# A state-space loop whose TensorE products are grouped by kind, with the gate bias as one bf16 product

## What was changed

Four things change. The gate bias times its multiplier is made once, ahead of the loop, split into three bf16 rows for all 2048 channels, written to DRAM and read back as a [3, 2048] tile; before, each group loaded its 256 values, multiplied them and split them in two fp32r rows. In a step one bf16 product of three rows of ones with it opens the gate's accumulation, in place of two fp32r products of one row that closed it. The order of TensorE's products within a step is new. The projection that a step began with stands at the end of the step before, and the transposes of y stand ahead of the mix.

```diff
-        bias_z = keep.sb("bias_z", [1, GF])
+        bz = keep.sb("bias_z", [3, DS], BF16)
+        ones = keep.sb("ones", [3, P], BF16)
+        bz_rows = nc.dram_tensor(name + "_bias_rows", (3, DS), BF16, kind="Internal").ap()
...
-        LOADS, PREP = 7, 13
+        LOADS, PREP = 6, 10
...
+                link(pool, s_bzc, m, nc.gpsimd.tensor_tensor(bzf[:, :], bzf[:, :], bzm[:, :], ALU.mult))
+                for q in range(3):
+                    link(pool, s_bzc, m, nc.gpsimd.tensor_copy(bz16[q][:, :], bzf[:, :]))
+                    if q < 2:
+                        link(pool, s_bzc, m, nc.gpsimd.tensor_tensor(bzf[:, :], bzf[:, :], bz16[q][:, :], ALU.subtract))
...
+                for q in range(3):
+                    sp.dma_start(bz_rows[q, :].rearrange("(c p) -> c p", p=P), bz16[q][:, :]).then_inc(s_bzw, 16)
+                sp.wait_ge(s_bzw, 3 * 16)
+                sp.dma_start(bz[:, :], bz_rows).then_inc(s_bz, 16)
...
+                def gate(it, n):
+
+                    slot, tt = steps[n][0], tile(n)
+                    for k in range(KD):
+                        product(nc, psZ[:, P:P + GF], [a[:, k, tt * P:(tt + 1) * P] for a in xT],
+                                [a[:, k, :] for a in wz[slot]], False, k == KD - 1)
+
                 def decays(it, n):
 
                     slot, tt = steps[n][0], tile(n)
+                    pe.wait_ge(s_zs, it * N + (n + 1))
                     pe.wait_ge(s_scan, it * N + (n + 1))
...
                     last.then_inc(s_a, 1)
-
-                def gate(it, n):
-
-                    (slot, b, c), mm, tt = steps[n], n // NC, tile(n)
+                    nc.tensor.matmul(psZ[:, P:P + GF], ones[:, :],
+                                     bz[:, bass.ds(it * (2 * GF) + n // (NB * NC) * GF, GF)], start=True, stop=False)
+
+                def scores(it, n):
+
+                    mm, c = n // NC, steps[n][2]
                     chunk = slice(c * P, (c + 1) * P)
                     if c == 0:
                         pe.wait_ge(s_ft, unit_at(it, mm + 1, 0))
-                    pe.wait_ge(s_zs, it * N + (n + 1))
-                    nc.tensor.matmul(psZ[:, 0:P], bT[mm % 2][:, chunk], cT[mm % 2][:, chunk], start=True, stop=True)
-                    for k in range(KD):
-                        product(nc, psZ[:, P:P + GF], [a[:, k, tt * P:(tt + 1) * P] for a in xT],
-                                [a[:, k, :] for a in wz[slot]], k == 0, False)
-                    nc.tensor.matmul(psZ[:, P:P + GF], ones[:, :], bz[slot][0][:, :], start=False, stop=False)
-                    nc.tensor.matmul(psZ[:, P:P + GF], ones[:, :], bz[slot][1][:, :], start=False, stop=True)\
+                    nc.tensor.matmul(psZ[:, 0:P], bT[mm % 2][:, chunk], cT[mm % 2][:, chunk], start=True, stop=True)\
                         .then_inc(s_z, 1)
...
                     project(0, 0, c, first=c == 0)
+                project(0, 1, 0)
                 def step(it, n):
-                    if there(it, n) and steps[n][2] < UNITS:
-                        project(it, n // NC + 1, steps[n][2])
                     if there(it, n):
                         decays(it, n)
-                    if there(it, n):
                         gate(it, n)
-                    if there(it, n):
+                        scores(it, n)
                         tokens(it, n)
+                    if there(it, n - 2):
+                        turn(it, n - 2)
                     if there(it, n - 1):
                         mix(it, n - 1)
                     if there(it, n - 3):
                         output(it, n - 3)
-                    if there(it, n - 2):
-                        turn(it, n - 2)
+                    if there(it, n + 1) and (n + 1) % NC < UNITS:
+                        project(it, (n + 1) // NC + 1, (n + 1) % NC)
```

More of the change, by code:

```diff
@@ L1686, in mamba @@
         mup_z = keep.sb("mup_z", [P, GF])
-        bias_z = keep.sb("bias_z", [1, GF])
-        wz, wx, wb, wo, bz = ([[keep.sb(f"{n}_{q}{j}", shape, F32R) for q in ("hi", "lo")] for j in range(2)]
-                              for n, shape in (("w_z", [P, KD, GF]), ("w_x", [P, KD, GF]), ("w_bc", [P, KD, 2 * S]),
-                                               ("w_o", [P, GK, D]), ("bias_z", [1, GF])))
-        LOADS, PREP = 7, 13
+        bz = keep.sb("bias_z", [3, DS], BF16)
+        ones = keep.sb("ones", [3, P], BF16)
+        bz_rows = nc.dram_tensor(name + "_bias_rows", (3, DS), BF16, kind="Internal").ap()
+        wz, wx, wb, wo = ([[keep.sb(f"{n}_{q}{j}", shape, F32R) for q in ("hi", "lo")] for j in range(2)]
+                          for n, shape in (("w_z", [P, KD, GF]), ("w_x", [P, KD, GF]), ("w_bc", [P, KD, 2 * S]),
+                                           ("w_o", [P, GK, D])))
+        LOADS, PREP = 6, 10
+        s_bz = keep.sem("bias_z")
         s_raw, s_prep, s_w, s_pool_passed = (keep.sem(n) for n in ("raw", "prep", "weights", "pool_passed"))
@@ L1699, in prepare @@
             if n == 1:
-                return nc.gpsimd.tensor_tensor(bias_z[:, :], bias_z[:, :], mup_z[0:1, :], ALU.mult)
-            if n == 2:
                 return nc.gpsimd.tensor_tensor(raw_o[:, :, :], raw_o[:, :, :],
                                                nw[:, bass.ds(g * GK, GK)].unsqueeze(2).to_broadcast([P, GK, D]), ALU.mult)
-            w = ((wz, raw_z), (wx, raw_x), (wb, raw_bc), (wo, raw_o), (bz, bias_z))[(n - 3) % 5]
+            w = ((wz, raw_z), (wx, raw_x), (wb, raw_bc), (wo, raw_o))[(n - 2) % 4]
             hi, lo, raw = w[0][slot][0], w[0][slot][1], w[1]
             every = (slice(None),) * len(raw.shape)
-            if n >= 8:
+            if n >= 6:
                 return nc.gpsimd.tensor_tensor(lo[every], raw[every], hi[every], ALU.subtract)
@@ L1718, in prep @@
                     pool.wait_ge(s_raw, count * (LOADS * 16) + LOADS * 16)
-                if n in (3, 8):
+                if n in (2, 6):
                     pool.wait_ge(s_prep, base + n)
-                if n == 2:
-                    wait_apart(pool, s_prep, base + 2, s_pool_passed)
+                if n == 1:
+                    wait_apart(pool, s_prep, base + 1, s_pool_passed)
                 prepare(pool, slot, g, n).then_inc(s_prep, 1)
@@ L1741, in load @@
                 .then_inc(s_raw, 16)
-            sp.dma_start(bias_z[:, :], b_in[one].rearrange("(o n) -> o n", o=1)).then_inc(s_raw, 16)
         def row(v, a, b):
@@ L1753, in mamba @@
             parts = s.sb("parts", [P, NT, 3 * H], BF16)
+            bzf, bzm = (s.sb(n, [DS // P, P]) for n in ("bias_z", "mup_z"))
+            bz16 = [s.sb(f"bias_z16_{q}", [DS // P, P], BF16) for q in range(3)]
+            s_bzl, s_bzc, s_bzw = (s.sem(n) for n in ("bias_z_loaded", "bias_z_chain", "bias_z_rows"))
             start = s.sb("start", [H, NT, P])
@@ L1766, in loads @@
                     sp.dma_start(dst[:, :], v_).then_inc(s_small, 16)
+                for src, dst in ((b_in, bzf), (mup, bzm)):
+                    sp.dma_start(dst[:, :], src[0:DS].rearrange("(c p) -> c p", p=P)).then_inc(s_bzl, 16)
                 with nc.allow_non_contiguous_dma(reason="parameters of one word a partition"):
@@ L1800, in constants, with bias_rows @@
                 nc.gpsimd.tensor_tensor(bib[:, :], bib[:, :], mub[:, :], ALU.mult).then_inc(s_pc, 1)
+                nc.gpsimd.memset(ones[:, :], 1.0)
+                pool.wait_ge(s_bzl, 2 * 16)
+                m = [0]
+                link(pool, s_bzc, m, nc.gpsimd.tensor_tensor(bzf[:, :], bzf[:, :], bzm[:, :], ALU.mult))
[3 more added lines that the diff above has]
+                        link(pool, s_bzc, m, nc.gpsimd.tensor_tensor(bzf[:, :], bzf[:, :], bz16[q][:, :], ALU.subtract))
+            def bias_rows(sp):
+                sp.wait_ge(s_bzc, 6)
+                for q in range(3):
+                    sp.dma_start(bz_rows[q, :].rearrange("(c p) -> c p", p=P), bz16[q][:, :]).then_inc(s_bzw, 16)
+                sp.wait_ge(s_bzw, 3 * 16)
+                sp.dma_start(bz[:, :], bz_rows).then_inc(s_bz, 16)
             with Stage(nc, name + "n") as n:
@@ L1805, in mamba @@
                                            v[:, :, :].rearrange("p t h -> p (t h)")),
-                          Extra(sync=loads, gpsimd=constants), Extra(sync=lambda sp: load(sp, 0)))
+                          Extra(sync=loads, gpsimd=constants), Extra(sync=lambda sp: load(sp, 0)), Extra(sync=bias_rows))
             psD = s.ps("D")
@@ L1916, in mamba @@
         with Stage(nc, name + "m") as s:
-            ones = s.sb("ones", [1, P], F32R)
             t0w, t0b = s.sb("tap_scale_x", [P, (G + 1) * GK]), s.sb("tap_bias_x", [P, (G + 1) * GK])
@@ L1988, in mamba @@
             block = s.block()
-            CARRY = {n + AHEAD: (1, 2 * n, min(2 * n + 2, PREP)) for n in range(7)}
-            CARRY.update({n + 20: (0, 2 * n, min(2 * n + 2, PREP)) for n in range(7)})
+            CARRY = {n + AHEAD: (1, 2 * n, 2 * n + 2) for n in range(PREP // 2)}
```

(14 more changed lines are left out.)

## The computation

```python
B, L, D_MODEL = (1, 128, 256)            # as written; the kernel runs it on 4 x 512 tokens
H, P, G, S = (32, 64, 8, 32)             # heads, head width, groups, state size
...
zxbcdt = (hidden_states @ W_in + b_in) * mup_vector
z = zxbcdt[..., :D_SSM]                  # the gate
xBC = zxbcdt[..., D_SSM:D_SSM + CONV_DIM]
dt = zxbcdt[..., D_SSM + CONV_DIM:]
...                                      # conv of 4 taps and silu on xBC; split into x, Bm, Cm
dt = jax.nn.softplus(dt + dt_bias)
a = jnp.exp(dt * -jnp.exp(A_log))
db = dt[..., None, None] * x[..., None] * Bh[:, :, :, None, :]
states = lax.associative_scan(combine, (a, db), axis=1)[1]
y = jnp.einsum('blhps,blhs->blhp', states, Ch) + D_param[None, None, :, None] * x
y = y.reshape(Bb, Ll, D_SSM) * jax.nn.silu(z)
yg = y.reshape(Bb, Ll, G, D_SSM // G)
var = jnp.mean(yg * yg, axis=-1, keepdims=True)
y = (yg * lax.rsqrt(var + EPS)).reshape(Bb, Ll, D_SSM) * norm_w
return y @ W_out + b_out
```

## The kernel as it stood

| | |
|---|---|
| time, median of 3 runs (lowest, highest) | 3250.17 us (3241.64, 3273.91) |
| the profiled execution: its own time, its span | 3270.26 us, 3268.5 us |
| granted TensorE clock over the span | 0.907 |
| TensorE busy (PE), weight loads (PEld) | 2900.7 us (89%), 2047.8 us (63%) |
| VectorE, GpSimd, ScalarE busy | 2081.8, 1498.8, 1306.7 us |
| instructions | 46,512 |

### Profiler output for the unedited kernel

The page is one execution under the profiler, slowest core; times in us unless marked ns, Lnnn a source line. Parts: engine busy times, 40 slices in busy tenths (PEclk is TensorE's granted clock), DMA queues, the critical chain, the costliest instruction groups (busy, mean ns, idle before and its releaser), DMA issues. The chain is left out here.

```text
span 3268.5 us, 46512 instructions
## 1 busy us (share of the span) xinstructions
PE 2900.7 (89%) x14488; PEld 2047.8 (63%) x14488; DVE 2081.8 (64%) x3606; ACT 1306.7 (40%) x2866; POOL 1498.8 (46%) x1589
## 2 busy tenths in 40 slices
PE   5996399999999999789939999987898885999998
PEld 2663267777777777546617888874444443788887
DVE  5223689888888898632254555565778875455554
ACT  2221245444444444412222222234878874222222
POOL 3332567777677787423331212104777774121210
PEclk7998679789888898789969999997999996999999
DMA  6113100000000000231121000000000001101000
GB/s 217 43 45 72 25 1 13 13 14 1 13 14 1 13 13 1 91 124 43 40 88 30 24 20 14 0 15 1 1 1 0 1 1 37 30 15 29 15 0 26
DMA packets 112898, 93.63 MB, mean 29 GB/s; under 512 B 58467, under 2 KB 99949, under 8 KB 112690
## 3 DMA queue, kind: packets, MB, share of 16 engines
q1 hardware_dynamic: 100978, 68.26, 7.1%
q0 software_dynamic: 7488, 18.63, 1.8%
q10 hardware_dynamic: 4224, 4.19, 0.4%
HBM read 76.37 MB, written 16.52 MB: 28 GB/s over the span
## 5 line engine op out<-in xcount | busy, mean ns | idle before, releaser
L1407 POOL TENSOR_TENSOR atm_probs_lo<-atm_probs,atm_probs_hi 128x512 fp32r<-128x512 f32 x256 | 330.8, 1307 | 115.4 <-ACT atm_probs_hi L1527 114.2
L534 ACT ACTIVATE f_e_h_hi<-f_e_h 128x512 fp32r<-128x512 f32 x192 | 121.4, 632 | 527.7 <-DVE f_e_h L626 527.7
L496 POOL TENSOR_TENSOR f_e_g_hi<-f_e_raw_g,zero 128x768 fp32r<-128x768 f32 x16 | 24.2, 1510 | 626.7 <-PE f6x_O L76 265.3
L2025 POOL TENSOR_TENSOR ssmm_mix<-ssmm_decay,ssmm_cb 128x512 f32<-128x512 f32 x128 | 178.9, 1398 | 225.6 <-DVE ssmm_decay L2280 165.5
L633 DVE TENSOR_TENSOR f_e_h_lo<-f_e_h,f_e_h_hi 128x512 fp32r<-128x512 f32 x192 | 159.1, 829 | 162.9 <-ACT f_e_h_hi L534 162.9
L2257 DVE SCALAR_TENSOR_TENSOR ssmm_conv<-ssmm_padded,ssm_conv_w_x,ssmm_conv 128x512 f32<-128x512 f32 x198 | 217.6, 1099 | 60.7 <-ACT ssmm_conv L2193 58.4
L1573 DVE TENSOR_REDUCE atm_row_max<-atm_S 128x1 f32<-128x512 f32 x256 | 170.7, 673 | 41.7 <-PE atm_S L1448 41.4
L1526 ACT ACTIVATE atm_probs<-atm_T 128x512 f32<-128x512 f32 x256 | 153.1, 598 | 83.7 <-PE atm_T L1467 82.7
L2131 PEld LDWEIGHTS ssmm_ps_y<-ssmm_xdt,ssmm_mix 128*128 128x128 f32 x1024 | 142.9, 216 | 35.4 <-issue 34.0
L2131 PE MATMUL ssmm_ps_y<-ssmm_xdt,ssmm_mix 128*128 128x64 f32 x1024 | 162.5, 309 | 0.0
L2280 DVE TENSOR_TENSOR_SCAN ssmm_decay<-ssmm_ps_decay,ssm_delta 128x512 f32<-128x512 f32 x128 | 155.0, 1211 | 1.5 <-PE ssmm_ps_decay L2089 1.2
(11 more groups left out here) (681 smaller groups left out, 9329.0 us busy)
## 6 DMA issues: line engine op xcount, KB each, us to landing
f_w_g<-in_L_ffn_w_dram SPq DMA_DIRECT2D x16, 512.0 KB, 9.0
f_w_u<-in_L_ffn_w_dram SPq DMA_DIRECT2D x16, 512.0 KB, 9.8
f_w_d<-in_L_ffn_w_dram SPq DMA_DIRECT2D x16, 512.0 KB, 10.5
f_e_raw_g<-in_L_ffn_wg_dram SPq DMA_DIRECT2D x32, 192.0 KB, 2.7
f_e_raw_u<-in_L_ffn_wu_dram SPq DMA_DIRECT2D x32, 192.0 KB, 3.7
f_e_raw_d<-in_L_ffn_wd_dram SPq DMA_DIRECT2D x16, 384.0 KB, 4.4
ssmn_back<-f_y_rows SPq DMA_DIRECT2D x8, 512.0 KB, 6.7
f4n_back<-f_y_rows SPq DMA_DIRECT2D x8, 512.0 KB, 5.9
```

What stands on the lines that cost most here:

```text
L1407: nc.gpsimd.tensor_tensor(pr[j][1][:, :], pT[j][:, :], pr[j][0][:, :], ALU.subtract)\
L2025: nc.gpsimd.tensor_tensor(mt[j][:, :, :], lt[j][:, :, :], cb[j][:, :].unsqueeze(1).to_broadcast([P, HG, P]), ALU.mult)\
```

## Expected

The prediction took TensorE to bound the state-space loop. Savings of 57 us (bias) and 15 (grouping) made 72, less some 12 for VectorE's limit and a possibly lower clock, giving 3190 us, range 3155 to 3228.

## Timing with the edit

The edit saved 1.1% of the run time.

The changed kernel took 3233.84 us (median of 4 runs, 3228.97 to 3236.17), the kernel before 3262.04 us beside it (3241.64 to 3279.07): ratio 0.9889, 95% interval 0.9842 to 0.9935. On the 3250.17 us of the start that is 3214 us, 36 us less. The profiled execution took 3228.97 us (span 3227.2).

The account below looks back on a forecast made before the run.

Parts of the forecast that it names:

- TensorE bounds the loop: State-space loop: TensorE busy 920 of 926 us, so what leaves its queue shortens the step until VectorE sets the pace.
- the 12 us taken off: Some 12 us off the saving, for stretches with VectorE near its limit and a granted clock that may fall.
- The bias term: Gate bias in the loop: one bf16 product for two one-row products saves 0.39 us a step at full clock, 57 in all.
- the 0.51 us counted for the pair: Queue time of the two one-row gate bias products in a step, taken as 805.24 - 804.73 us.
- The grouping term: New product order in a step: one to two entries fewer at 0.07 to 0.1 us, 15 us in all.
- the projection's entry: Projection's first products behind the y transposes: 0.07 us for entering that kind, dropped by the new order.
- The granted clock may fall when the engine works more densely: TensorE's clock may fall under denser work; part of the some 12 us taken off the saving.
- Waits should not grow: Loop: GpSimd, ScalarE and VectorE keep their order, and earlier projection and y transposes hand them work sooner.
- The way to the slower side: y transposes ahead of the mix wait 1 us a step; step grows 0.5 us, about 3310 us; slower by over 1%: 0.06.
- the sum of 72 us: Loop saving before deductions: 57 us from the bias plus 15 us from the grouping.

## Review

### Why the prediction was right in direction and wrong in its sum

The prediction said 3190 us, 60 us less, in a range of 3155 to 3228. The measured ratio of 0.9889 gives 3214 us, 36 us less: the side and the range held, the sum did not.

The main cause of the gain is TensorE's granted clock in the state-space loop: 0.88 before and 0.95 after, 218 us against 78 us at 1.2 GHz. The loop became 57 us shorter. Of these, 4 us are shorter cycles (25.95 to 25.83 us for four steps at full clock, 32 times) and 53 the clock, less new waits: 140 us fewer at the lower clock are worth an estimated 62 us (a step took 12.79 us there and 7.13 at full clock), and TensorE's waits grew by 8, from 6.1 to 14.3 us. The clock rose because the two products of one row were gone. With the bias product alone changed, 85 us were left at the lower clock; with the order alone changed, 203. And with the same two products spread over 128 rows, and nothing else changed in the loop, the kernel before had 76 us at the lower clock and a ratio of 0.9721 (0.9663 to 0.9778). Whether the idle rows themselves trigger the falls, or the short stalls where a product of few rows meets one of many, is not settled, as both went together. Waits were not behind the old falls: with three of the four conv taps cut to a quarter of their columns, which relieves VectorE, the kernel before still had 265 us at the lower clock, in one run.

The Trainium skill, TensorE: Matmul & The Clock Gate, "What's actually happening", says that the gate follows how busy the engine has been. By that rule alone an engine busy 918.55 of 924.6 us, as before the change, should have kept its clock; it had 0.88, so the measurement decides here. The Trainium skill, TensorE: Matmul & The Clock Gate, "Part 3: Packing small matmuls — row/col tiling", says that with fewer than 128 rows most of the array sits idle. The run with 128 rows goes with that, 76 us at the lower clock against 218 for as many products, but does not prove it to be the reason.

Step by step:

- "TensorE bounds the loop": right, and more than was said. With VectorE relieved by the same cut of the conv, the changed kernel's cycle at full clock stayed at 25.83 us. The part of the 12 us taken off for VectorE being near its limit had no ground in the cycle; VectorE acts through rare waits.
- The bias term, 0.39 us a step and 57 us in all: mis-sized. Two one-row products held the queue 1.72 us a cycle of four steps, the bf16 product holds it 0.83, so 0.22 us a step, 28 us in 128 steps. Two things were missed. The new product was given the pace of a gate product (0.12 us), but it has three rows between groups of 96 and 128 and holds the queue 0.21 us. And the 0.51 us counted for the pair held 0.08 us by which the last gate product runs over its pace; that did not go, as a 32-row product now follows it (0.21 us).
- The grouping term, 15 us saved: wrong in sign. What it priced, the projection's entry, came (0.28 us a cycle). But the transposes of y, put between a 32-row transpose and the mix, rose from 0.62 to 1.38 us a cycle, and the transpose of B from 0.43 to 0.71; less the projection's gain that is a loss of 24 us in 32 cycles. Put back behind the output product, with all else of the change kept, they gave a loop of 845.9 us in place of 867.3 and a ratio of 0.9761 (0.9693 to 0.9829). The prediction counted kinds by data type and did not look at rows.
- "The granted clock may fall when the engine works more densely": the sign was wrong, and this is the step that mattered. It rose, and brought 53 us net of the new waits, where the shorter cycles brought 4.
- "Waits should not grow": wrong, by 8 us in the waits themselves. TensorE now waits 10.2 us in the loop for the gated y, in 17 places, where it had not. Falls of the clock follow such waits: with VectorE relieved the waits went, and 7 us at the lower clock were left of 78. The way to the slower side, 1 us a step, did not come about.

The two large errors offset each other in part: at full clock the sum of 72 us was in truth 4, the 28 of the bias less the 24 of the grouping, and the clock brought 53. That the time still fell within the range was in good part luck. The later stages, whose code is the same, took 13 us more in the profile after, with 27 us more at the lower clock. They varied in the other kernels too (249 to 286 us at the lower clock, to the end of the clock records), and what sets that was not tested.

The order is not what helped. Alone, with the one-row bias products kept, it gave a ratio of 1.0036 (1.0002 to 1.0070); the bf16 bias alone, in the old order, gave 0.9758 (0.9690 to 0.9826), better than both together.

### What to carry to other kernels

Before pricing what a product costs in TensorE's queue, read the mean granted clock of the stretch: if it is below 1 with the engine never idle, look for products of few rows, since filling or removing them can bring more than their own length. Price a reordering from the starts of successive products, by the number of rows on either side of each group and not by data type alone. A cycle taken wholly at full clock and the loop less its cycles are two numbers that should be predicted separately.

### What the runs showed of the hardware

- TensorE's clock fell with the engine busy without a gap: in the kernel before, 29 of the 32 falls counted came with no more than 0.57 us between the starts of two products; with the two one-row products of a step spread over 128 rows, the same number of products left 76 us at the lower clock instead of 218. That these one-row products bring the falls is shown; whether by their idle rows or by the stalls beside them is not. One product of three rows a step left 7 us once the waits were gone.
- Short waits also cost clock: each of the 10 falls counted in the changed kernel followed a gap of 0.7 to 2.1 us between starts of products, and the time at the lower clock in that loop was 78 us against 7 without the waits for VectorE. Not every gap does it: 5 of 15 brought no fall.
- A change in the number of rows between successive products costs TensorE time at full clock although type and columns stay: last gate product, two bias products and entry to the transposes took 0.63 us with one-row bias products and 0.37 us with 128-row ones. Two 128x128 fp32 transposes held the queue 0.14 us between 128-row neighbours and 0.37 us between 32-row ones.
- Relieving VectorE of part of the conv (92 us of its work), in a loop that TensorE bounds, took 45 us from it in one run (867.3 to 822.3 us), with TensorE's cycle unchanged: all of it waits and clock.
